# A second back phase whose next batch's chain runs between the taps of the present one

### What is the reference?

```python
y = out_y[:, 0] + inv_y[:, 0] + wh_y + invwh_y
y = jnp.moveaxis(y.reshape(Bn, D_INNER, h, w), 1, -1)
y = _layernorm(y, out_norm_w, out_norm_b)
y = y * jax.nn.silu(z)
x_ll = y @ out_proj_w.T
...
pooled = x_high.mean((2, 3))
attn = jax.nn.sigmoid(jax.nn.relu(pooled @ se_w1.T + se_b1) @ se_w2.T + se_b2)
x_high = x_high * attn[:, :, None, None]
x_rec_in = jnp.concatenate([x_ll[:, :, None], x_high.reshape(Bn, C, 3, h2, w2)], axis=2).reshape(Bn, 4 * C, h2, w2)
x_rec = jax.lax.conv_general_dilated(x_rec_in, rec_w, (1, 1), [(pp, pp), (pp, pp)], lhs_dilation=(2, 2), feature_group_count=C, dimension_numbers=('NCHW', 'OIHW', 'NCHW'))
...
x = x + x_rec
```

### What was edited?

A function of its own for the second back phase replaces the general one. The four batches stand in the program one after the other, without loops. The padded bands have two tiles, so that the bands of the next batch can be written while the present ones are read. The chain of batch b+1 is divided over the program of batch b on VectorE (behind taps 2, 5, 10 and 13 of 36) and on TensorE (between the four groups of products). Of parity 0,1's bottom half VectorE keeps the first 18 taps and TensorE takes the other 18, so that there are four PSUM additions and three others. Mean and variance of a half share one PSUM bank with its projection. In the first batch the 72 diagonal matrices are made between the sum and the scaling, not ahead of the sum. Loads follow, with one tile for each operand.

```diff
-                        for i in range(36):
-                            for n, (py, px, at, nrows) in enumerate(((1, 0, 0, W), (1, 1, 0, W), (0, 1, 16, 16))):
-                                ...
+    HALF_TAPS = 18
+    SUM_AT, CENTRE_AT, SCALE_AT, GATE_AT = 2, 5, 10, 13
...
+        pad = [sb(f"pad{i}", [C, 4, RP * RP]) for i in range(2)]
+        cn = [ChannelNorm(sb, sem, 2, mean[:, :], ps[0:C, 4 + u, :], ps[0:C, 4 + u, :], EPS, f"cn{u}") for u in range(2)]
...
+            def _(pe):
...
+                def rec_product(b, px, k, i0):
+                    if k == 0 and px == 0:
+                        pe.wait_ge(scaled, 3 * b + 3)
+                        pe.wait_ge(chunk_out, 2 * b + 2)
+                    if b > 0:
+                        pe.wait_ge(rec_add, NADD * (b - 1) + px * 2 + k + 1)
+                    for i in range(i0, 36):
+                        last = pe.matmul(ps[0:C, px * 2 + k, :], diag[:, px * 36 + i, :], rec_src(b, 0, px, i, 16 * k, 16),
+                                         start=(i == i0), stop=(i == 35))
+                    last.then_inc(rec_filled, 1)
+                mean_sum(0)
+                squeeze(0)
+                var_sum(0)
+                excite(0)
+                project(0)
+                pe.wait_ge(diag_done, 72)
+                for b in range(B):
+                    more = b + 1 < B
+                    rec_product(b, 0, 0, 0)
+                    if more:
+                        mean_sum(b + 1)
+                        squeeze(b + 1)
+                    rec_product(b, 0, 1, 0)
+                    if more:
+                        var_sum(b + 1)
+                        excite(b + 1)
+                    rec_product(b, 1, 0, 0)
+                    if more:
+                        project(b + 1)
+                    rec_product(b, 1, 1, HALF_TAPS)
...
+            def _(act):
...
+                for b in range(B):
+                    for u in range(2):
+                        cn[u].scalar_square(act, b)
+                    for u in range(2):
+                        cn[u].scalar_rstd(act, b)
+                    act.wait_ge(se_sum, 2 * b + 1)
+                    act.activation(hid[:, :], ps[0:18, 6, 0:1], ACT.Relu, bias=se1b[:, 0:1], scale=1.0 / L).then_inc(se_act, 1)
...
+            def _(dve):
...
+                direction_sum(0)
+                for px in range(2):
+                    for i in range(36):
+                        s, t, _, _ = rec_tap(0, px, i)
+                        dve.tensor_scalar(diag[:, px * 36 + i, :], ident[:, :], rec[:, s, t:t + 1], None, ALU.mult).then_inc(diag_done, 1)
+                    if px == 0:
+                        centre(0)
+                scale(0)
+                gate_product(0)
+                for b in range(B):
+                    more = b + 1 < B
+                    dve.wait_ge(scaled, 3 * b + 3)
+                    if b > 0:
+                        wait_alone(dve, rec_add, NADD * b, mark)
+                    dve.wait_ge(chunk_out, 2 * b + 2)
+                    for i in range(36):
+                        for n, (py, px, at, nrows, count) in enumerate(((1, 0, 0, W, 36), (1, 1, 0, W, 36), (0, 1, 16, 16, HALF_TAPS))):
+                            if i >= count:
+                                continue
...
+                        if more and i == SUM_AT:
+                            direction_sum(b + 1)
+                        if more and i == CENTRE_AT:
+                            centre(b + 1)
+                        if more and i == SCALE_AT:
+                            scale(b + 1)
+                        if more and i == GATE_AT:
+                            gate_product(b + 1)
+                    xv = square(xres[:, :], XW)
+                    wait_alone(dve, xres_loaded, 16 * (b + 1), mark)
+                    for n, (px, k) in enumerate(((0, 0), (0, 1), (1, 0), (1, 1))):
+                        at = xv[:, 32 * k:32 * k + 31:2, px::2]
+                        dve.wait_ge(rec_filled, b * 4 + n + 1)
+                        dve.tensor_tensor(at, square(ps[0:C, px * 2 + k, :], W), at, ALU.add).then_inc(rec_add, 1)
...
-                back_phase(nc, f"back{k}", False, W, layer)
+                back_second(nc, f"back{k}", W, layer)
```

More of the change, by code:

```diff
@@ L1777, in _, with back_second, sb, sem @@
                 add_residual(NQ - 1)
+def back_second(nc, tag, W, dram):
+    L = W * W
+    RJ = MM // W
+    RP = W + 2
+    XW, XL = 64, 64 * 64
+    NADD = 7
+    HALF_TAPS = 18
+    SUM_AT, CENTRE_AT, SCALE_AT, GATE_AT = 2, 5, 10, 13
+    with ExitStack() as ctx:
+        def sb(name, shape, dt=F32):
+            return ctx.enter_context(nc.sbuf_tensor(f"{tag}_{name}", shape, dt))
+        def sem(name):
+            return nc.alloc_semaphore(f"{tag}_{name}")
+        col = sb("col", [C, 2, CH])
+        row = sb("row", [C, 2, CH])
+        xc = sb("xc", [C, 2, CH])
+        acc = sb("acc", [C, 2, CH])
+        gate = sb("gate", [C, 2, CH])
+        dsk = sb("dsk", [C, 2, 4])
+        dsum = sb("dsum", [C, 2, 3])
+        mean = sb("mean", [C, C])
+        lng = sb("lng", [C, 2, 2])
+        wout = sb("wout", [C, 2, C])
+        gated = [sb(f"gated{u}", [C, 2, MM]) for u in range(2)]
+        ident = sb("ident", [C, C])
+        rec = sb("rec", [C, 4, 36])
+        diag = sb("diag", [C, 72, C])
+        se1 = sb("se1", [C, 3, 18])
+        se2 = sb("se2", [18, 3, C])
+        se1b = sb("se1b", [18, 1])
+        se2b = sb("se2b", [C, 3])
+        pooled = sb("pooled", [C, 3])
+        hid = sb("hid", [18, 1])
+        attn = sb("attn", [C, 3])
+        pad = [sb(f"pad{i}", [C, 4, RP * RP]) for i in range(2)]
+        padv = [[square(pad[i][:, s, :], RP) for s in range(4)] for i in range(2)]
+        high = sb("high", [C, 3, L])
+        xres = sb("xres", [C, XL])
+        rout = sb("rout", [C, 2, L])
+        rout01 = sb("rout01", [C, MM])
+        ps = ctx.enter_context(nc.psum_tensor(f"{tag}_ps", [P, 8, MM], F32))
+        w_loaded = sem("w_loaded")
+        d_sum = sem("d_sum")
+        cleared = sem("cleared")
+        diag_done = sem("diag_done")
+        rows_loaded = sem("rows_loaded")
+        gate_loaded = sem("gate_loaded")
+        high_loaded = sem("high_loaded")
+        xres_loaded = sem("xres_loaded")
+        acc_step = sem("acc_step")
+        affine = [sem(f"affine{u}") for u in range(2)]
+        gate_done = [sem(f"gate_done{u}") for u in range(2)]
+        projected = [sem(f"projected{u}") for u in range(2)]
+        chunk_out = sem("chunk_out")
+        se_sum = sem("se_sum")
+        se_act = sem("se_act")
+        scaled = sem("scaled")
+        rec_filled = sem("rec_filled")
+        rec_step = [sem(f"rec_step{n}") for n in range(3)]
+        rec_add = sem("rec_add")
+        out_sent = sem("out_sent")
+        mark = sem("mark")
+        cn = [ChannelNorm(sb, sem, 2, mean[:, :], ps[0:C, 4 + u, :], ps[0:C, 4 + u, :], EPS, f"cn{u}") for u in range(2)]
+        def rec_tap(py, px, i):
+            s, ky, kx = i // 9, i // 3 % 3, i % 3
+            return s, (2 * ky + 1 - py) * 6 + 2 * kx + 1 - px, ky, kx
+        def rec_src(b, py, px, i, at, nrows):
+            s, _, ky, kx = rec_tap(py, px, i)
+            return padv[b % 2][s][:, at + ky:at + ky + nrows, kx:kx + W]
+        with nc.Block() as block:
+            @block.sync
+            def _(sp):
+                for dst, src in [(dsk[:, :, :], dram["dskip"]), (mean[:, :], dram["mean2"]), (lng[:, :, :], dram["lng"]),
+                                 (wout[:, :, :], dram["wout"]), (ident[:, :], dram["ident96"]), (rec[:, :, :], dram["rec"]),
+                                 (se1[:, :, :], dram["se1"]), (se2[:, :, :], dram["se2"]), (se1b[:, :], dram["se1b"]),
+                                 (se2b[:, :], dram["se2b"])]:
+                    sp.dma_start(dst, src).then_inc(w_loaded, 16)
+                def load_rows(b):
+                    for dst, src in [(row[:, :, :], dram["y"][b * 4 + 2]), (xc[:, :, :], dram["xc"][b * 2]), (col[:, :, :], dram["y"][b * 4 + 4])]:
+                        sp.dma_start(dst, src.rearrange("(h p) n -> p h n", h=2)).then_inc(rows_loaded, 16)
+                def load_gate(b):
+                    sp.dma_start(gate[:, :, :], dram["gate"][b * D:(b + 1) * D].rearrange("(h p) n -> p h n", h=2)).then_inc(gate_loaded, 16)
+                def load_high(b):
+                    sp.dma_start(high[:, :, :], dram["bands"][b * C:(b + 1) * C]).then_inc(high_loaded, 16)
+                    sp.dma_start(pooled[:, :], dram["pooled"][b * C:(b + 1) * C]).then_inc(high_loaded, 16)
+                def load_xres(b):
+                    sp.dma_start(xres[:, :], dram["x"][b * C:(b + 1) * C]).then_inc(xres_loaded, 16)
+                load_rows(0)
+                load_gate(0)
+                load_high(0)
+                load_xres(0)
+                for n in range(1, B):
+                    sp.wait_ge(acc_step, 4 * n)
+                    load_rows(n)
+                    for u in range(2):
```

(133 more changed lines are left out.)

305 lines of the change are left out of this document (removed).

### What did one profiled run look like?

One profiled execution on the slowest core, in us unless ns is written; L12 is line 12 of the kernel. 1 busy time (PEld: TensorE's weight loads), 2 busy tenths in 40 slices (PEclk: granted clock), 3 DMA queues, 4 the chain that ended last, 5 costly groups with the idle time before them and its releaser, 6 DMA issues. The chain is left out here.

```text
span 9287.9 us, 125207 instructions
## 1 busy us (share of the span) xinstructions
PE 8112.6 (87%) x33788; PEld 3688.5 (40%) x33788; DVE 7674.7 (83%) x6133; ACT 6519.7 (70%) x11656; POOL 5482.7 (59%) x3094
## 2 busy tenths in 40 slices
PE   8997699999999999999999977788699997877777
PEld 2332344444444444444444432233244443222222
DVE  7887599999999999999999978767399997986545
ACT  2221699999999999999999975111499997012444
POOL 1322599999999999999999960000398995000000
PEclk9999899999999999999999989899799998887777
DMA  1232456655655656656565679110355655110000
GB/s 49 79 80 76 103 145 149 148 147 144 150 149 140 155 144 147 152 144 151 147 149 144 149 169 232 37 46 18 84 144 143 150 148 142 32 48 18 14 16 19
DMA packets 377954, 1046.04 MB, mean 113 GB/s; under 512 B 90652, under 2 KB 93884, under 8 KB 372746
## 3 DMA queue, kind: packets, MB, share of 16 engines
q1 hardware_dynamic: 367884, 977.54, 42.5%
q0 software_dynamic: 8672, 58.64, 2.4%
q10 hardware_dynamic: 896, 4.72, 0.2%
HBM read 815.13 MB, written 225.53 MB: 112 GB/s over the span
## 5 line engine op out<-in xcount | busy, mean ns | idle before, releaser
L682 POOL TENSOR_TENSOR scan_hc<-scan_h,scan_crep 128x1024 f32<-128x1024 f32 x1920 | 4515.3, 2374 | 107.4 <-DVE scan_h L640 93.1
L640 DVE TENSOR_TENSOR_SCAN scan_h<-scan_dA,scan_carry,scan_ps_b 128x1024 f32<-128x1024 f32 x1536 | 3517.8, 2334 | 247.9 <-PE scan_ps_b L348 110.1
L531 ACT ACTIVATE scan_outer<-scan_duT,scan_bT 128x192 f32<-128x192 f32 x6452 | 2459.5, 465 | 0.1
L485 ACT ACTIVATE scan_dA<-scan_drep,scan_rates 128x1024 f32<-128x1024 f32 x1928 | 2236.0, 1160 | 56.3 <-DVE scan_h L640 44.6
L356 PE MATMUL scan_ps_y<-scan_hc,scan_sel 128*64 128x512 f32 x7720 | 2103.0, 624 | 0.0
L348 PEld LDWEIGHTS scan_ps_b<-scan_ident,scan_outer 128*128 128x128 f32 x9632 | 1055.9, 142 | 837.8 <-issue 430.8
L348 PE MATMUL scan_ps_b<-scan_ident,scan_outer 128*128 128x128 f32 x9632 | 1323.6, 281 | 65.1 <-DVE scan_h L640 42.6
L632 DVE TENSOR_TENSOR scan_ps_b<-scan_ps_b,scan_brep 128x1024 f32<-128x1024 f32 x720 | 875.1, 1215 | 203.8 <-PE scan_ps_b L348 202.5
L640 DVE TENSOR_TENSOR_SCAN scan_h<-scan_dA,scan_ps_b 128x1024 f32<-128x1024 f32 x384 | 858.0, 2274 | 101.9 <-PE scan_ps_b L348 96.5
L973 POOL COPY front_xct<-front_xcn 96x512 f32 (+1 forms) x80 | 228.0, 2921 | 1134.5 <-ACT front_xcn L1105 1134.5
L348 PEld LDWEIGHTS scan_ps_b<-scan_ident,scan_duT 128*128 128x128 f32 x5760 | 638.8, 142 | 479.2 <-DVE scan_h L640 255.5
(11 more groups left out here) (224 smaller groups left out, 8323.9 us busy)
## 6 DMA issues: line engine op xcount, KB each, us to landing
scan_crep<-scratch_c SPq DMA_DIRECT2D x1296, 256.0 KB, 4.3
scan_drep<-scratch_delta SPq DMA_DIRECT2D x492, 256.0 KB, 7.8
scan_brep<-scratch_b SPq DMA_DIRECT2D x488, 256.0 KB, 5.2
scratch_y<-scan_ysb SPq DMA_DIRECT2D x164, 384.0 KB, 4.4
scan_xu<-scratch_xc SPq DMA_DIRECT2D x84, 512.0 KB, 8.9
scratch_delta<-scan_ex SPq DMA_DIRECT2D x84, 512.0 KB, 5.6
scan_ysb<-scratch_y SPq DMA_DIRECT2D x80, 384.0 KB, 10.7
scan_xu<-scratch_xc SPq DMA_DIRECT2D x168, 128.0 KB, 9.2
```

The lines of the kernel that those rows point to most:

```text
L485: act.activation(dA[:, i % ARING, :], drep[parity][g][:, :], ACT.Exp, scale=rates[parity][:, col:col + 1]).then_inc(exp_done, 1)
L531: last = act.activation(outer[(parity + p) % 2][:, blk, :, n, :], duT[parity][:, blk, :, 0, :], ACT.Copy, scale=bT[parity][:, blk, col:col ...
L640: dve.tensor_tensor_scan(h[:, i % HRING, step], dA[:, i % ARING, step], ps_b[:, i % 2, step], start, ALU.mult, ALU.add).then_inc(scan_done, 1)
L682: pool.tensor_tensor(hc[:, i % CRING, :], h[:, i % HRING, :], crep[slot(pair)][:, :], ALU.mult).then_inc(prod_done, 1)
```

### How long did it take before?

| | |
|---|---|
| median of 3 runs | 9284.38 us (9279.35 to 9293.54) |
| profiled execution: time, span | 9289.41 us, 9287.9 us |
| second back phase, first instruction to last addition | 7816.7 to 8435.5 us of the span |
| busy shares of the whole span | PE 87%, DVE 83%, ACT 70%, POOL 59% |
| 7872 to 7985 us, taps of the first batch | PE 95.64 us busy, DVE 112.97, granted clock 0.91 |
| 7985 to 8022 us, chain of the second batch | PE 17.48 us busy, DVE 14.03, ACT 19.72, granted clock 0.64 |

### Faster or slower?

New time over old: 0.997, so close to no change.

The median is 9258.73 us (9247.51 to 9271.96, 9 runs) against 9289.57 us (9274.79 to 9297.07, 9 runs) of the kernel before beside it: ratio 0.997 (95% interval 0.9961 to 0.9979), about 28 us less, between 20 and 36 (the two medians lie 31 us apart).

The account below looks back on a forecast made before the run. VectorE was taken to set the time, waiting on TensorE's program order: batches of 146 + 147 + 147 + 116 = 556 us against 564, plus about 4 from the start, gave 12 us less, 9272 us; 8 in 10 between 9256 and 9290.

Parts of the forecast that it names:

- within 0.2%: Whole kernel: time stays within 0.2% of the kernel before; chance 0.63.
- faster by over 0.2%: Whole kernel: more than 0.2% faster than the kernel before; chance 0.28.
- The path: Second back phase: VectorE's 117 us batch becomes 147 us, waiting some 30 us for mean and variance behind TensorE's quarters.
- the start and the first batch: Phase start: diagonals moved behind the first sum give about 4 us; first of four batches takes 146 us.
- 3 us for the clock after idling: TensorE's first quarter: 3 us more after idling, on top of about 31 us for 36 taps.
- Slower by a clock that stays low: TensorE's clock low for a whole quarter in three chain batches: 28 us each, 9356 us; slower overall had chance 0.09.
- Without the two waits 9180 us: VectorE in the second back phase: without its waits for mean and variance, the kernel would take 9180 us.

### Why was the prediction right and where its sum was off?

The likeliest time was 9272 us, 12 us less than before, most likely within 0.2%. Measured were 28 us less, 0.3%: inside the range of 9256 to 9290 us, 2.7 us above its lower end, but faster by over 0.2%, which had been given 0.28. The gain was more than twice the one forecast, so the range held narrowly.

**The path was right.** VectorE sets the time, and its own work in a batch with a chain, mostly taps (one multiply-add of the inverse transform each), would be about 117 us; it was 115.9 in the second batch, 144.9 less 29.0 of waits. The prediction said that it would instead take 147 us, counted from one batch's additions to the next, since it stands still: TensorE, in its program order, reaches the next batch's mean only behind its first quarter (one group of 36 taps' products, 31 to 34 us) and the variance only behind the second. Measured were 145.2 and 146.0 us for the second and third batch. The two halves were to be scaled at 74 and 78 us after the additions' start; in the second batch they were at 73.3 and 77.2. This is the main cause of the outcome: VectorE's taps became 47.7 us shorter in the four batches, but its waits grew from 90.6 to 113 us, 91 of them ahead of centring and scaling, and with one more addition a batch 23.5 us of the phase were left. With centring, scaling and gate moved to later taps (8, 21 and 23 in place of 5, 10 and 13), and nothing else, those 91 us fell to about 1 and the kernel took 9203.3 us, 80.6 less than the kernel before.

**Apart, the two halves of the change are worth little, which the prediction did not say.** It set the moved taps against the waits in one sum. With the 18 moved taps given back to VectorE the kernel took 9294.46 us, 0.12% more than the kernel before, so the chain between the taps brings nothing by itself at these places. With the moved taps kept and the chain behind the additions again it took 9260.13 us, as good as the whole change; there too the moved taps shortened no batch (112.0 to 115.3 us from first tap to last addition, before 113.4), because VectorE then waited for TensorE's last group, which holds them (44.6 us in the four batches). By its trace that kernel is faster because ScalarE writes the bands before the projection, so that three chains are 15.4 us shorter, and because its start is 43.4 us instead of 49.3. No run had the rewrite with neither half of the change. An estimate adds up four batches of taps at 113.4 us as before, and the three chains (93.6 us) and the start (43.4) as measured with the chain behind the additions: 590.6 us, next to the 589.7 of the whole change. If it holds, the whole gain is that of the start and of ScalarE's order, and the chain at these places took back what the moved taps gave. At the later places the two halves together gave 80.6 us. So moved taps pay only if VectorE has other work for the time, and the chain between the taps pays only once its waits are short.

**The term that was mis-sized is the start and the first batch.** The start, from VectorE's first instruction of the phase to its first tap, was to give 4 us and gave 7.6; the first batch was to take 146 us and took 142.1; the last 116 and took 114.6; the two between gave 2.8 more. In the start the prediction named the moved diagonals alone. VectorE's waits ahead of the first centring, scaling and tap fell from 22.5 us to 4.9, while it now waits 10.2 us for the loads, which the diagonals covered before. Two other things shortened these waits, and no run separates them. ScalarE writes the bands before the projection: the wait ahead of the first tap is 4.94 us where it was 10.18. And it went from the logarithm to the exponential without loading a table. ScalarE's timeline, first batch of after:

```profile
7842.17 0.59 ACT L800 ACTIVATE back_cn_lnv<-back_ps 96x512 f32<-96x512 f32 x1 [1.26 <-PE back_ps L811]
...
7842.79 0.63 ACT L802 ACTIVATE back_cn_rstd<-back_cn_lnv 96x512 f32<-96x512 f32 x1
...
7844.72 0.59 ACT L800 ACTIVATE back_cn_lnv<-back_ps 96x512 f32<-96x512 f32 x1 [1.30 <-PE back_ps L811]
7845.35 0.63 ACT L802 ACTIVATE back_cn_rstd<-back_cn_lnv 96x512 f32<-96x512 f32 x1
```

0.62 us lie between the starts of the two operations, and in the later batches (8069.34 and 8071.25) 1.91 us, as in the first batch before the change (1.90), with a load of 1.28 us between them; so the two halves came 2.55 us apart instead of 3.85. The second half's root was ready at 7845.98, before VectorE was through with the diagonals at 7846.70, and the scaling waited for nothing. The first batch was shorter in TensorE's first quarter, where the prediction had 3 us for the clock after idling: it took 31.12 us at a granted clock of 1.00, behind only 1.01 us of idling. The second and third batch's, after 15 us of idling, took 33.5 and 34.2 at 0.93 and 0.91.

**Slower by a clock that stays low** did not come: no quarter took more than 34.3 us, and in that one the granted clock was 0.91. **Without the two waits 9180 us** was 23 us too good: with the waits gone, at the later places, the kernel took 9203.3 us, as TensorE, at 128 us a batch, came to set the pace and VectorE waited 44.0 us for its last groups.

### What carries over to other kernels?

Work that is moved between the iterations of another engine's loop takes the place of its producers in every queue that it passes: read where in each engine's program order the producer stands, and put the consumer behind that time, not where it looks evenly spread. Before work is moved off the engine that sets the time, ask what that engine will wait for next; here 12 us a batch were moved, and with the chain behind the additions about all of it (9.9 to 13.3 us) turned into waiting for the engine that got it. A busy share of VectorE of 100% in the taps and 38% in the chain, as before the change, says that overlap is worth something, and the sum of the waits, not the share, says how much of it has been had.

### What did the runs show of the hardware?

Each product of 96 x 96 with 512 columns in f32 appears as two instructions, which begin 0.43 us apart where the granted clock is 1.00 (the level of 2.4 GHz), so a quarter of 36 taps took 31.1 us. After 15 us of idling it took 33.5 and 34.2 (granted clock 0.93 and 0.91), and after only 4.9 us of idling 33.2 to 34.3 (0.94 to 0.91). It wasn't always so much: the three and a half quarters of the last batch, after 14.46 us of idling, took 110.17 us, 1.3 us more than at 31.12 a quarter.

A switch between the tables of ScalarE took 1.28 us; the function before it had ended 0.02 us ahead of it, and the next began 0.01 to 0.02 us behind it (with the chain behind the additions: logarithm to 7994.02, load at 7994.04, exponential at 7995.34). A chain of the later batches had four of them for two logarithms and two exponentials. The Trainium skill's page "ScalarE: Activation LUTs", section "What ACT_TABLE_LOAD costs", gives 1283 ns for the load itself and adds a drain of about 1380 ns. The trace agrees with the first figure; the second does not show in these switches. The same page of the Trainium skill says in "Table sets: the hidden batching unit" that logarithm and exponential share a set and need one load; the first batch agrees, with no load between them, and in the later batches, behind the sigmoid, the program as built loads a table for each.
